# Inverse norms read through a PSUM bank, a feed-forward scale folded into its weights, and new instruction orders

## The chip, the cores and the metric

The kernel runs on one core of one Trainium2 chip. The metric is the device time of one launch in microseconds (us), the median of the runs. Names in what follows: PE is TensorE, DVE is VectorE, ACT is ScalarE, POOL is GpSimd, SP is SyncE, whose queue starts nearly all DMAs. SBUF is the working memory; PSUM is the matmul output memory, here eight banks of 128 partitions by 512 fp32 numbers.

## The reference, cut to what matters

The input `x` is four sequences of 1024 tokens with 128 features. It goes through a windowed-attention block, a global causal attention, and the same windowed-attention block again:

```python
x = x + 0.5 * ffn(layernorm(x), ...)      # first pass: 2 layers
x = x + attn(layernorm(x), W_qkv)         # global causal attention, one head of 128
x = x + 0.5 * ffn(layernorm(x), ...)      # second pass: the same 2 layers
...
def _layer(x, wqkv, qs, ksc, wo, lg, lb, w1, b1, w2, b2):
    qkv = shift_token(x) @ wqkv            # 128 -> 3 x 512, 8 heads of 64
    q = l2norm(q) * qs; k = l2norm(k) * ksc
    q, k = rotary_xpos(q, k)
    x = x + local_attention(q, k, v) @ wo  # windows of 64 keys and the 64 before
    h = shift_token(x)
    h = (h - mu) / jnp.sqrt(var + 1e-05) * lg + lb
    a, g = jnp.split(h @ w1 + b1, 2, axis=-1)
    return x + (a * gelu(g)) @ w2 + b2
```

`l2norm` divides each head's 64 numbers by the root of the sum of their squares. `lg` and `lb` are one scale and one offset per feature, `w1` is 128 x 682.

## The kernel before, in words

**Tiles.** A tile is 128 tokens. The windowed attention works on one tile of one layer at a time: 4 sequences x 8 tiles x 2 layers x 2 passes = 128 local tiles. The global attention has 32 tiles. Norms, the feed-forward part (ff) and the loads work on groups of four tiles: 32 ff groups. Two sequences (lanes 0 and 1) run at once, interleaved, and two rounds cover the four.

**One local tile.** Each step is a stage with a name, bound to an engine. PE transposes the tile (`xT`). ACT rounds the result to a short fp32 (`hi`), DVE makes the rest (`lo`). PE computes `q`, `k` and `v` into a bank each, in three matmuls of 512 columns. ACT squares q and k (`sq_q`, `sq_k`, lines 825 and 828) and copies v out. DVE multiplies q by the cosines into `rope_a` and its swapped halves by the sines into `rope_b` (`rope_q`, the pair of lines 989 and 991), and the same for k (`rope_k`). DVE sums the squares per head (`sums`, line 996). POOL adds `rope_b` to `rope_a` (`add_q`, `add_k`, line 1110), clips the 16 sums (line 1114) and raises them to the power -0.5 (`inv`, line 1116, tile `inv_norm`). DVE multiplies the 1024 columns of `rope_a` by the 16 inverse norms (`roped`, line 1004, both inputs in SBUF). PE transposes q and k (`tq`, `tk`, line 667), ACT copies them out, PE makes the scores (lines 679 and 686). DVE takes maxima (line 1010), ACT takes exponentials in eight pieces (`exp0`, `exp1`, line 851). DVE inverts the sums (`inv_sum`, line 1016), POOL multiplies all 1024 columns (`scale`, line 1122). PE transposes (`tp0`, `tp1`), ACT copies, PE multiplies with v (`mix`) and with `wo`, and DVE adds to `y` (`attend`).

**One ff group.** SP shifts tokens by four DMAs (`ff_shift`). DVE takes statistics, POOL computes the inverse deviation (`ff_rstd`, lines 1127 and 1130), DVE normalises (line 941), PE transposes (`ffT`). ACT then applies `ln_g` and `ln_b` twice, into the rounded `nT_hi` (line 866) and into the full `nT` (line 867), and DVE subtracts the two (`nT_lo`, line 1032). PE multiplies by `w1` (lines 733 to 735), ACT takes gelu, DVE multiplies (line 1039), PE multiplies by `w2` (line 743), DVE adds.

**What sets the order.** `Plan` plays the stages through in Python before the kernel is built. Each stage has a cost in ns, the stages it follows, an age and, for PE's, the banks it fills. Whenever an engine is free, it takes the ready stage with the lowest age plus the number in `BIAS`; a stage whose ACT function isn't the loaded one counts `TURN_TABLE` more. The order in which stages are taken is the program of each engine. A bank is bound to a fill in the same play, and is free again after the stage in `DRAINED_BY`: before the change, the bank of k is free after `rope_k`. On the chip each engine runs its list strictly in order and waits on semaphores.

**Before the first stage** DVE and ACT split the weights: ACT rounds `w1` (line 800), DVE subtracts (line 913), and only then does DVE take the first statistics (line 931).

## Time and profile before

| | us |
|---|---|
| median of 3 runs | 1639.91 |
| lowest, highest | 1639.22, 1640.56 |
| the profiled execution, as timed | 1641.83 |
| its span, first to last instruction | 1640.0 |

| engine | busy us | share of the span |
|---|---|---|
| PE (matmuls) | 1399.1 | 85% |
| DVE | 1314.0 | 80% |
| ACT | 1265.1 | 77% |
| POOL | 1116.4 | 68% |

Busy time is time in which an instruction of the engine runs. What an instruction loses to another engine while it already runs is part of its busy time; what it waits for before it starts is idle time, put down to the releaser. The mean granted TensorE clock was 0.957 of full speed.

### The profile page before, as it was taken

What the parts mean: (1) busy time and instruction counts of PE and PEld (TensorE: products, weight loads), DVE (VectorE), ACT (ScalarE), POOL (GpSimd) and SP (SyncE); (2) the same over time, 40 slices, a digit from 0 to 9 for tenths busy, and PEclk for the clock granted to TensorE, in tenths of its full rate; (3) what the DMA queues carried; (4) which work ended last, traced back from release to release, by engine and by line L of the source; (5) the groups of instructions that cost most, each with busy time, mean ns of one, the idle gap of its engine ahead of it and who ended that gap; (6) DMA issues with size and microseconds to landing.
All of it is one profiled execution on the core that took longest, in us unless ns stands there. A gap on an engine that the chain in (4) does not pass through costs nothing.

```text
span 1640.0 us, 40698 instructions
## 1 busy us (share of the span) xinstructions
PE 1399.1 (85%) x15216; PEld 1136.0 (69%) x15216; DVE 1314.0 (80%) x2661; ACT 1265.1 (77%) x3816; POOL 1116.4 (68%) x768
## 2 busy tenths in 40 slices
PE   1788898899989988888988888999988889898875
PEld 1667676787777777776776766777776777776764
DVE  6886978789787988878878798888986888986762
ACT  2687888777777788877979778887776778897773
POOL 3885878656754887777677679665674667886570
PEclk9899999999999999999999999999998999999988
DMA  5010111101011101112111111110100011111010
GB/s 180 20 34 21 30 34 27 30 20 25 21 24 24 34 21 34 46 27 53 28 27 44 30 46 34 27 24 20 29 23 20 21 27 28 34 40 30 21 33 20
DMA packets 68592, 53.76 MB, mean 33 GB/s; under 512 B 39216, under 2 KB 51888, under 8 KB 68400
## 3 DMA queue, kind: packets, MB, share of 16 engines
q1 hardware_dynamic: 67536, 50.05, 12.8%
q8 instruction: 125, 2.05, 0.5%
q10 hardware_dynamic: 864, 1.12, 0.2%
q14 instruction: 67, 0.55, 0.1%
HBM read 9.20 MB, written 2.10 MB: 7 GB/s over the span
## 4 chain that ended last, share of the span: by engine, by line
DVE 31%; PE 25%; POOL 15%; ACT 12%; issue 8%; SPq 4%; DMA 3%; DVEq 0%; POOLq 0%; ACTq 0%
POOL inv_norm L1116 7%; DVE rope_a L1004 5%; POOL rope_a L1110 5%; ACT probs L851 5%; DVE rope_b L991 4%; DVE rope_a L989 4%; DVE neg_max L1010 3%; PE bank L743 3%; DMA shifted<-y 3%; PE bank L667 3%; PE bank L696 2%; DVE normed L941 2%; PE bank L686 2%; PE bank L717 2%; DVE norm L996 2%
## 5 line engine op out<-in xcount | busy, mean ns | idle before, releaser
L1110 POOL TENSOR_TENSOR rope_a<-rope_a,rope_b 128x512 f32<-128x512 f32 x256 | 368.5, 1446 | 192.1 <-DVE rope_b L991 190.8
L851 ACT ACTIVATE probs<-bank,neg_max 128x128 f32<-128x128 f32 x1024 | 366.8, 385 | 80.9 <-DVE neg_max L1010 79.5
L1116 POOL TENSOR_TENSOR inv_norm<-norm,minus_half 128x16 f32<-128x16 f32 x128 | 376.6, 2942 | 10.7
L1122 POOL TENSOR_TENSOR probs<-probs,inv_sum 128x1024 f32<-128x1024 f32 x128 | 252.4, 1972 | 173.8 <-DVE inv_sum L1016 173.7
L1004 DVE TENSOR_TENSOR rope_a<-rope_a,inv_norm 128x1024 f32<-128x1024 f32 x128 | 224.2, 1751 | 41.7 <-POOL inv_norm L1116 40.4
L851 ACT ACTIVATION_READ_ACCUMULATOR probs<-bank,neg_max 128x1 f32 x1024 | 229.4, 224 | 0.0
L667 PE MATMUL bank<-ident,rope_a 128*128 128x128 f32 x1024 | 155.8, 289 | 72.6 <-DVE rope_a L1004 61.9
L989 DVE TENSOR_TENSOR rope_a<-bank,cos_t 128x512 f32<-128x512 f32 x256 | 174.2, 681 | 49.1 <-ACT squares L825 38.5
L667 PEld LDWEIGHTS bank<-ident,rope_a 128*128 128x128 f32 x1024 | 119.9, 147 | 102.0 <-DVE rope_a L1004 85.1
L659 PE MATMUL bank<-wqkv_lo,hT_hi 128*128 128x512 f32 x384 | 184.1, 479 | 7.3 <-DVE rope_b L991 2.0
L696 PE MATMUL bank<-ident,probs 128*128 128x128 f32 x1024 | 163.8, 288 | 30.5 <-POOL probs L1122 24.1
L1010 DVE TENSOR_REDUCE neg_max<-bank 128x4 f32<-128x512 f32 x256 | 169.8, 680 | 23.9 <-PE bank L686 22.8
L858 ACT ACTIVATE pT<-bank 128x512 f32<-128x512 f32 x256 | 156.6, 615 | 39.2 <-PE bank L696 38.4
L991 DVE TENSOR_TENSOR rope_b<-bank,sin_t 128x512 f32<-128x512 f32 x256 | 174.2, 680 | 0.0
L696 PEld LDWEIGHTS bank<-ident,probs 128*128 128x128 f32 x1024 | 126.7, 148 | 54.9 <-POOL probs L1122 32.2
L717 PE MATMUL bank<-wo,oT 128*128 128x128 f32 x1024 | 143.8, 285 | 16.3 <-ACT oT L862 15.0
L660 PE MATMUL bank<-wqkv_hi,hT_lo 128*128 128x512 f32 x384 | 157.0, 409 | 0.0
L661 PE MATMUL bank<-wqkv_hi,hT_hi 128*128 128x512 f32 x384 | 155.9, 406 | 0.0
L996 DVE TENSOR_REDUCE norm<-squares 128x16 f32<-128x1024 f32 x128 | 154.3, 1205 | 0.7 <-ACT squares L828 0.7
L717 PEld LDWEIGHTS bank<-wo,oT 128*128 128x128 f32 x1024 | 130.3, 196 | 32.9 <-ACT oT L862 24.9
L686 PE MATMUL bank<-kT,qT 64*64 64x128 f32 x4096 | 135.4, 271 | 0.0
L686 PEld LDWEIGHTS bank<-kT,qT 64*64 64x64 f32 x4096 | 122.7, 134 | 9.3 <-issue 0.8
(119 smaller groups left out, 3008.9 us busy)
## 6 DMA issues: line engine op xcount, KB each, us to landing
v_even<-v_odd SPq DMA_DIRECT2D x240, 128.0 KB, 2.3
shifted<-y SPq DMA_DIRECT2D x32, 128.0 KB
shifted<-y SPq DMA_DIRECT2D x32, 112.0 KB
y<-in_x SPq DMA_DIRECT2D x8, 256.0 KB, 6.2
x<-in_x SPq DMA_DIRECT2D x8, 256.0 KB, 5.4
out_x<-x SPq DMA_DIRECT2D x8, 256.0 KB, 2.5
probs<-in_wqkv SPq DMA_DIRECT2D x1, 768.0 KB, 6.4
pT<-in_wqkv SPq DMA_DIRECT2D x1, 768.0 KB, 8.1
```

Of the source, the lines that this page charges most:

```text
L667: mm = pe.transpose(b[:, c * P:(c + 1) * P], rope_a[:, k % RING, j * INNER + c * P:j * INNER + (c + 1) * P], ident[:, :])
L686: mm = pe.matmul(pair[h][64 * win:64 * win + 64, c * P:(c + 1) * P], qT[r, k % RING, c, win * 64:win * 64 + 64], q.kT[r, c, k0:k0 + 2 * WI ...
L696: mm = pe.transpose(b[:, c * P:(c + 1) * P], probs[:, shared_slot("local", s, m), h * PAIRS + c, :], ident[:, :])
L717: mm = pe.matmul(b[:, 0:D], oT[:, k % RING, c, :], wo[:, lay, c, :], start=(c == 0), stop=(c == PAIRS - 1))
L851: ins = act.activation(probs[:, shared_slot("local", s, m), i, :], b[:, c * P:(c + 1) * P], ACT.Exp, bias=neg_max[:, k % RING, i:i + 1], s ...
L989: dve.tensor_tensor(rope_a[:, k % RING, cols].rearrange("p (h d) -> p h d", h=HEADS), b[:, :].rearrange("p (h d) -> p h d", h=HEADS), cos, ...
L991: ins = dve.tensor_tensor(rope_b[:, cols].rearrange("p (h a d) -> p h a d", h=HEADS, a=2), b[:, :].rearrange("p (h a d) -> p h a d", h=HEA ...
L1004: dve.tensor_tensor(rows, rows, inv, ALU.mult).then_inc(roped_ready, 1)
L1010: dve.tensor_reduce(neg_max[:, k % RING, h * PAIRS:(h + 1) * PAIRS], b[:, :].rearrange("p (c k) -> p c k", c=PAIRS), AX.X, ALU.max, negate ...
L1110: pool.tensor_tensor(rope_a[:, k % RING, cols], rope_a[:, k % RING, cols], rope_b[:, cols], ALU.add).then_inc((added_q, added_k)[j], 1)
L1116: pool.tensor_tensor(inv_norm[:, k % RING, :], norm2[:, k % RING, :], minus_half[:, :], ALU.pow).then_inc(inv_norm_ready, 1)
L1122: pool.tensor_tensor(probs[:, slot, :, :], probs[:, slot, :, :], inv, ALU.mult).then_inc(probs_ready, 1)
```

## The change

It has three parts.

1. **Inverse norms through the bank of k.** A new stage `inv_out` on ACT copies the 16 inverse norms of a tile into the first 16 columns of the bank that held k, after DVE's `rope_k` has read it (it waits on `products_k` and `inv_norm_ready`). `roped` waits on the new semaphore `inv_in_bank`, and reads the inverse norms from that bank in place of SBUF. The bank is now free only after `roped`. POOL's `inv` waits for the `inv_out` of two tiles before, to overwrite its SBUF slot.
2. **Scale and offset of the ff norm.** Before the first stage, DVE multiplies `w1` by `ln_g` (two instructions of 128x725), ACT rounds that product and DVE makes its rest; PE multiplies `ln_b` by `w1` in 12 one-column matmuls, and DVE adds the result to `b1`. In each ff group ACT then only copies the transposed rows into `nT_hi` once; the second activation and the tile `nT` are gone, and `nT_lo` is the bank minus `nT_hi`, so the bank of `ffT` is free after `nT_lo`.
3. **Orders.** Costs in `Plan` are new, stages in the list `LOCKED` are made longer in the play where DVE and POOL would run them at once, and `BIAS` holds other numbers for nearly every stage. Each engine's list comes out in another order.

The diff, cut to its core:

```diff
+        add("inv_out", s, m, "ACT", 110, [("inv", s, m), ("rope_k", s, m)], age)
+        add("roped", s, m, "DVE", 1160, [("inv_out", s, m), ("add_q", s, m), ("add_k", s, m)], age)
...
-        add("nT", s, f, "ACT", 1350, [("ffT", s, f)], age)
+        add("nT", s, f, "ACT", 490, [("ffT", s, f)], age)
...
+                if key[0] in LOCKED:
+                    cost += max(0, ports["POOL" if e == "DVE" else "DVE"] - now)
+                    ports[e] = now + cost
...
-        "scale": 2, "scores": -2.25, "sq_k": -1, "tk": -1, "tp0": 1.25, "tq": -2, "up1": -1.5, "up2": 0.25, "v": 2,
+        "scale": 4.25, "scores": -2.75, "sq_k": -1.5, "sq_q": 0.25, "store": 5, "sums": -0.25, "tk": -1, "tp0": 1.25,
...
+LOCKED = ("i_norm", "ff_norm", "g_norm", "pass_out", "add_q", "add_k", "scale")
-DRAINED_BY = {"xT": "lo", "q": "rope_q", "k": "rope_k", "v": "v_out", "tq": "qT", "tk": "kT", "s0": "exp0", "s1": "exp1",
+DRAINED_BY = {"xT": "lo", "q": "rope_q", "k": "roped", "v": "v_out", "tq": "qT", "tk": "kT", "s0": "exp0", "s1": "exp1",
...
             for lay in range(LAYERS):
-                act.activation(w1_hi[:, lay, :], w1_raw[lay], ACT.Copy).then_inc(rounded, 1)
+                act.wait_ge(w1_gain_ready, lay + 1)
+                act.activation(w1_hi[:, lay, :], w1_gained[lay], ACT.Copy).then_inc(rounded, 1)
...
+                if stage == "inv_out":
+                    act.wait_ge(products_k, k + 1)
+                    act.wait_ge(inv_norm_ready, k + 1)
+                    act.activation(bank("k", s, m)[:, 0:2 * HEADS], inv_norm[:, k % RING, :], ACT.Copy).then_inc(inv_in_bank, 1)
...
-                    act.activation(nT_hi[:, :], b[:, :], ACT.Identity, bias=ln_b[:, lay:lay + 1], scale=ln_g[:, lay:lay + 1])
-                    ins = act.activation(nT[:, :], b[:, :], ACT.Identity, bias=ln_b[:, lay:lay + 1], scale=ln_g[:, lay:lay + 1])
+                    act.activation(nT_hi[:, :], b[:, :], ACT.Copy).then_inc(nT_ready, 1)
...
-            for lay in range(LAYERS):
-                split_rest(w1_lo[:, lay, :], w1_raw[lay], w1_hi[:, lay, :], LAYERS + lay + 1)
-            dve.wait_ge(loaded, 16 * LOADS)
+            for lay in range(LAYERS):
+                dve.tensor_scalar(w1_gained[lay], w1_raw[lay], ln_g[:, lay:lay + 1], None, ALU.mult).then_inc(w1_gain_ready, 1)
+            dve.wait_ge(bias_sums, 1)
+            biases = b1[:, :, :, :].rearrange("p l a c -> p (l a c)")
+            dve.tensor_tensor(biases, banks[0][:, 0:LAYERS * 2 * N_CHUNKS], biases, ALU.add).then_inc(set_up, 1)
+            for lay in range(LAYERS):
+                split_rest(w1_lo[:, lay, :], w1_gained[lay], w1_hi[:, lay, :], LAYERS + lay + 1)
...
-                    dve.wait_ge(inv_norm_ready, k + 1)
-                    inv = inv_norm[:, k % RING, :].unsqueeze(2).to_broadcast([P, 2 * HEADS, HEAD_D])
+                    dve.wait_ge(inv_in_bank, k + 1)
+                    inv = bank("k", s, m)[:, 0:2 * HEADS].unsqueeze(2).to_broadcast([P, 2 * HEADS, HEAD_D])
                     rows = rope_a[:, k % RING, :].rearrange("p (h d) -> p h d", d=HEAD_D)
                     dve.tensor_tensor(rows, rows, inv, ALU.mult).then_inc(roped_ready, 1)
...
-                    dve.tensor_tensor(nT_lo[:, :], nT[:, :], nT_hi[:, :].bitcast(fp32), ALU.subtract).then_inc(nT_lo_ready, 1)
+                    dve.tensor_tensor(nT_lo[:, :], bank("ffT", s, m)[:, :], nT_hi[:, :].bitcast(fp32), ALU.subtract).then_inc(nT_lo_ready, 1)
...
                 if stage == "inv":
                     pool.wait_ge(summed, k + 1)
+                    if k >= RING:
+                        pool.wait_ge(inv_in_bank, k - RING + 1)
```

How the lists move is shown at one tile, the 28th local tile of lane 1's run, in the middle of the program. In these rows the line number is followed by the instruction, what it writes and reads, and the size.

POOL around that tile's power (`inv`), which is the second line of 1116 here, before:

```order
L1110 TENSOR_TENSOR rope_a<-rope_a,rope_b 128x512 x2
L1114 TENSOR_SCALAR norm<-norm 128x16
L1116 TENSOR_TENSOR inv_norm<-norm,minus_half 128x16
L1122 TENSOR_TENSOR probs<-probs,inv_sum 128x1024
L1110 TENSOR_TENSOR rope_a<-rope_a,rope_b 128x512 x2
L1114 TENSOR_SCALAR norm<-norm 128x16
L1116 TENSOR_TENSOR inv_norm<-norm,minus_half 128x16
L1122 TENSOR_TENSOR probs<-probs,inv_sum 128x1024
```

and after, where line 1138 is the add, 1144 the clip, 1146 the power and 1152 the scaling (the tile's power is the second of 1146):

```order
L1144 TENSOR_SCALAR norm<-norm 128x16
L1146 TENSOR_TENSOR inv_norm<-norm,minus_half 128x16
L1138 TENSOR_TENSOR rope_a<-rope_a,rope_b 128x512
L1152 TENSOR_TENSOR probs<-probs,inv_sum 128x1024
L1138 TENSOR_TENSOR rope_a<-rope_a,rope_b 128x512
L1144 TENSOR_SCALAR norm<-norm 128x16
L1146 TENSOR_TENSOR inv_norm<-norm,minus_half 128x16
L1138 TENSOR_TENSOR rope_a<-rope_a,rope_b 128x512 x2
```

Before, both adds of a tile stand ahead of its power, and the scaling of another tile right behind it. After, the add of k stands behind the power. Over the program the power is ahead of `add_k` in 1 of 128 tiles before and in 117 after; the instruction right behind a power is a scaling in 62 tiles before and in 14 after, and `add_k` of the same tile in 92 after.

DVE around that tile's `roped` (line 1004), before:

```order
L989 TENSOR_TENSOR rope_a<-bank,cos_t 128x512
L991 TENSOR_TENSOR rope_b<-bank,sin_t 128x512
L996 TENSOR_REDUCE norm<-squares 128x16
L1044 TENSOR_TENSOR y<-bank,y 128x512
L1016 RECIPROCAL inv_sum<-row_sum 128x8
L1004 TENSOR_TENSOR rope_a<-rope_a,inv_norm 128x1024
L989 TENSOR_TENSOR rope_a<-bank,cos_t 128x512
```

and after, where 1019 is the sine product of the other lane's q, 1050 is `attend`, 1038 the maxima, 996 to 1005 are `lo`, 1032 is `roped` and 1044 is `inv_sum`:

```order
L1019 TENSOR_TENSOR rope_b<-bank,sin_t 128x512
L1050 TENSOR_TENSOR y<-bank,y 128x128
L1038 TENSOR_REDUCE neg_max<-bank 128x4 x2
L996 TENSOR_TENSOR hT_lo<-bank,hT_hi 64x128
L1001 TENSOR_TENSOR hT_lo<-bank,hT_hi 64x127
L1005 TENSOR_TENSOR hT_lo<-bank,hT_hi 64x1
L996 TENSOR_TENSOR hT_lo<-bank,hT_hi 64x128
L1001 TENSOR_TENSOR hT_lo<-bank,hT_hi 64x127
L1005 TENSOR_TENSOR hT_lo<-bank,hT_hi 64x1
L1032 TENSOR_TENSOR rope_a<-rope_a,bank 128x1024
L959 BN_STATS stats_ff<-shifted 128x6 x4
```

Ahead of `roped` there now stand more instructions of other tiles, and it reads a bank. `sums` of a tile is ahead of its `rope_k` in 8 of 128 tiles before and in all 128 after.

ACT around that tile's `inv_out` (line 855), which has no counterpart before; 875 is a quartet of exponentials, 848 a square, 882, 886, 858 and 863 are copies out of banks:

```order
L882 ACTIVATE pT<-bank 128x512
L875 ACTIVATE probs,row_sum<-bank,neg_max 128x128 x4
L855 ACTIVATE bank<-inv_norm 128x16
L848 ACTIVATE squares<-bank 128x512
L875 ACTIVATE probs,row_sum<-bank,neg_max 128x128 x4
L886 ACTIVATE oT<-bank 128x512
```

The copy stands between two quartets of the other lane, so these stand behind its wait. Over the program ACT's list holds 99 changes between the exponential and the gelu table before, and 83 after.

## Rows read from the trace of the kernel before

**Rows 1.** Page, part 1: each engine, busy us, share, instructions.

```profile
PE 1399.1 (85%) x15216; PEld 1136.0 (69%) x15216; DVE 1314.0 (80%) x2661; ACT 1265.1 (77%) x3816; POOL 1116.4 (68%) x768
```

**Rows 2.** Windows: stretch, length, busy per engine, PEclk, DMA share, GB/s.

```profile
400.00:600.00 200.00, 179.83 (x1875) 144.62 (x1879) 166.48 (x363) 155.23 (x469) 135.16 (x92) 0.97 0.11 26
```

**Rows 3.** Page, part 4: the chain that ended last, by engine and by line.

```profile
DVE 31%; PE 25%; POOL 15%; ACT 12%; issue 8%; SPq 4%; DMA 3%; DVEq 0%; POOLq 0%; ACTq 0%
POOL inv_norm L1116 7%; DVE rope_a L1004 5%; POOL rope_a L1110 5%; ACT probs L851 5%; DVE rope_b L991 4%; DVE rope_a L989 4%; DVE neg_max L1010 3%; PE bank L743 3%; DMA shifted<-y 3%; PE bank L667 3%; PE bank L696 2%; DVE normed L941 2%; PE bank L686 2%; PE bank L717 2%; DVE norm L996 2%
```

**Rows 4.** Groups by form: shapes xcount | busy, mean ns | idle before, releasers.

```profile
L1116 POOL TENSOR_TENSOR inv_norm<-norm,minus_half 128x16 f32<-128x16 f32 x128 | 376.6, 2942 | 10.7
L1110 POOL TENSOR_TENSOR rope_a<-rope_a,rope_b 128x512 f32<-128x512 f32 x256 | 368.5, 1446 | 192.1 <-DVE rope_b L991 190.8
...
L1122 POOL TENSOR_TENSOR probs<-probs,inv_sum 128x1024 f32<-128x1024 f32 x128 | 252.4, 1972 | 173.8 <-DVE inv_sum L1016 173.7
...
L1004 DVE TENSOR_TENSOR rope_a<-rope_a,inv_norm 128x1024 f32<-128x1024 f32 x128 | 224.2, 1751 | 41.7 <-POOL inv_norm L1116 40.4 <-issue 0.7
...
L834 ACT ACTIVATE qT<-bank 128x512 f32<-128x512 f32 x128 | 78.2, 611 | 62.9 <-PE bank L667 62.5
...
L877 ACT ACT_TABLE_LOAD x50 | 64.2, 1283 | 12.0 <-PE bank L735 11.2
L851 ACT ACT_TABLE_LOAD x45 | 57.7, 1283 | 0.8
L941 DVE TENSOR_SCALAR normed<-shifted,mean_var_ff,rstd_ff 128x128 f32<-128x128 f32 x128 | 55.5, 495 | 4.6 <-POOL rstd_ff L1130 4.6
...
L1032 DVE TENSOR_TENSOR nT_lo<-nT,nT_hi 128x512 fp32r<-128x512 f32 x32 | 25.3, 792 | 7.0 <-ACT nT L867 6.8
L866 ACT ACTIVATE nT_hi<-bank,ln_b,ln_g 128x512 fp32r<-128x512 f32 x32 | 25.2, 787 | 28.6 <-PE bank L723 28.5
L867 ACT ACTIVATE nT<-bank,ln_b,ln_g 128x512 f32<-128x512 f32 x32 | 25.1, 783 | 0.0
```

**Rows 5.** Single lines: instruction xcount: duration min/median/max, first and last start.

```profile
L1004 DVE TENSOR_TENSOR rope_a<-rope_a,inv_norm x128: 1171/1388/2830, 42.2 to 1593.5; 128x1024 f32<-128x1024 f32 x128
...
L1110 POOL TENSOR_TENSOR rope_a<-rope_a,rope_b x256: 1260/1282/2811, 35.6 to 1588.5; 128x512 f32<-128x512 f32 x128
...
L989 DVE TENSOR_TENSOR rope_a<-bank,cos_t x256: 631/681/693, 34.2 to 1587.0; 128x512 f32<-128x512 f32 x128
...
L1032 DVE TENSOR_TENSOR nT_lo<-nT,nT_hi x32: 635/693/2137, 137.1 to 1624.4; 128x512 fp32r<-128x512 f32 x32
...
L819 ACT ACTIVATE hT_hi<-zero_col x16: 201/202/203, 104.8 to 1577.9; 64x1 fp32r<-64x1 f32 x16
```

**Rows 6.** Timeline of the shown tile: start, us, engine, line, operation [idle before].

```profile
801.35 0.67 DVE L991 TENSOR_TENSOR rope_b<-bank,sin_t 128x512 f32<-128x512 f32 x1
...
803.66 2.93 POOL L1116 TENSOR_TENSOR inv_norm<-norm,minus_half 128x16 f32<-128x16 f32 x1
...
806.56 1.90 POOL L1122 TENSOR_TENSOR probs<-probs,inv_sum 128x1024 f32<-128x1024 f32 x1
...
806.73 2.81 DVE L1004 TENSOR_TENSOR rope_a<-rope_a,inv_norm 128x1024 f32<-128x1024 f32 x1 [1.83 <-POOL inv_norm L1116]
```

**Rows 7.** Waits of PE: waiting line <- releaser: us in total, times, longest.

```profile
PE bank L733 <- DVE nT_lo L1032: 17.1, 10, 2.7
...
PE bank L667 <- DVE rope_b L991: 5.4, 6, 2.4
PE bank L696 <- DVE rope_b L991: 4.5, 9, 1.0
```

**Rows 8.** Timeline of the start: start, us, engine, line, operation.

```profile
19.96 1.51 ACT L800 ACTIVATE w_hi<-rope_a 128x725 fp32r<-128x725 f32 x2 [0.41 <-DMA rope_a<-in_w]
...
22.65 1.74 DVE L913 TENSOR_TENSOR w_lo<-rope_a,w_hi 128x725 fp32r<-128x725 f32 x2
24.47 0.87 DVE L931 BATCH_NORM_STATS2 stats_input<-y 128x6 f32<-128x128 f32 x4
```

More of the change, by code:

```diff
@@ L185, in local_tile @@
         add("rope_k", s, m, "DVE", 1200, [("sq_k", s, m), of("add_k", one)], age)
[L186 to L187 removed]
+        add("add_q", s, m, "POOL", 1300, [("rope_q", s, m)], age)
+        add("add_k", s, m, "POOL", 1300, [("rope_k", s, m)], age)
         add("sums", s, m, "DVE", 1240, [("sq_k", s, m)], age)
[L189 to L190 removed]
+        add("inv", s, m, "POOL", 3290, [("sums", s, m), of("inv_out", two)], age)
+        add("inv_out", s, m, "ACT", 110, [("inv", s, m), ("rope_k", s, m)], age)
+        add("roped", s, m, "DVE", 1160, [("inv_out", s, m), ("add_q", s, m), ("add_k", s, m)], age)
         add("tq", s, m, "PE", 440, [("roped", s, m), of("scores", two)], age, ["tq"])
@@ L300, in play @@
         idle_at = {e: 0 for e in DELAY}
+        ports = {"DVE": 0, "POOL": 0}
         events, now, table = {}, 0, "exp"
@@ L635, in _ @@
             pe.wait_ge(loaded, 16 * LOADS)
+            pe.wait_ge(w1_loaded, 32)
+            for lay in range(LAYERS):
+                for part in range(2):
+                    for c, (at, _) in enumerate(HID_CHUNKS):
+                        j = (lay * 2 + part) * N_CHUNKS + c
+                        first = part * HID + at
+                        mm = pe.matmul(banks[0][:, j:j + 1], w1_raw[lay][:, first:first + P], ln_b[:, lay:lay + 1], start=True, stop=True)
+            mm.then_inc(bias_sums, 1)
             pe.wait_ge(set_up, SET_UP)
```

40 lines of the change are left out of this document (21 added, 19 removed), and 2 rows, old and new, of the table DRAINED_BY.

## The prediction

> **What bounds the kernel now.** I read the busy times first. No engine is full: PE 85%, DVE 80%, ACT 77%, POOL 68% [rows 1], and in a stretch of the middle PE is busy for 179.8 of 200 us and DVE for 166.5 [rows 2]. So the reader should see four engines that hand work to each other, none of which alone sets the pace, with PE's 1399.1 us as the floor. The chain of waits says how the end is made up: DVE 31%, PE 25%, POOL 15%, ACT 12% [rows 3]. Of single lines, POOL's power stands first with 7%, then `roped` on DVE (L1004) and POOL's adds (L1110) with 5% each.
>
> Then the durations. `roped` does the same work 128 times, yet takes 1171 ns at least, 1388 in the median and 2830 at most [rows 5], with a mean of 1751 [rows 4]. The timeline of one tile shows why [rows 6]. POOL's power ends at 806.59 (803.66 + 2.93), POOL goes on at 806.56 with a scaling of 1.90 us, DVE starts `roped` at 806.73 and ends it at 809.54, which is 1.08 us after the scaling's end at 808.46. So `roped` got nothing done while the scaling ran, and then took its bare time. It works the other way as well: POOL's add has a minimum of 1260 and a maximum of 2811 [rows 5], mean 1446 [rows 4]. The 256 cosine products, which read one input from a bank, stay between 631 and 693 ns [rows 5], under the same POOL load. The stall thus belongs to a DVE instruction with both inputs in SBUF against POOL, and in the order before, POOL's next instruction is right behind the power that `roped` waits for, so that `roped` mostly arrives second.
>
> **Part 1, the bank.** On DVE, `roped` falls to its bare time: 128 x (1.751 - 1.171) = 74 us less [rows 4, 5]. That is 33% of its 224.2 us. Its 5% of the chain is about 87 us, so about 29 us of it lie on the chain. I take 29, with 0 and 74 as ends. On POOL the adds lose at most 256 x (1.446 - 1.260) = 48 us, or 13% of 368.5 [rows 4, 5]; of their 5% of the chain that is 10. I take 10, ends 0 and 48.
>
> Does an input from a bank make `roped` slower in itself? The cosine product, with one, takes 681 ns for 512 columns in the median; `nT_lo`, with both in SBUF and as many columns, 693 [rows 5]. So the bank costs nothing that can be seen, and I add nothing. The Trainium skill ("VectorE: DVE Perf Modes", the section on the TRN2 errata) gives a DVE operation 58 cycles plus the columns from SBUF and 120 plus the columns from PSUM. As an estimate from that page, 62 cycles at 0.96 GHz are 65 ns a tile, 8 us over 128 tiles, and the forecast would be some 3 us later; the rows here don't show it.
>
> The new copy `inv_out` is not in the trace. The nearest below is a one-column copy out of SBUF at 202 ns [rows 5]; the nearest above is a 512-column copy at 611 [rows 4]. On the line between them 16 columns are 0.21 us. 128 x 0.21 = 27 us more on ACT; the ends are 26 and 78. The skill's page "ScalarE: Activation LUTs" (What ACT_TABLE_LOAD costs) gives 186 ns plus 0.833 ns a column for an activation with immediate scale and bias, as an estimate 0.20 us, and says in its walkthrough that a result goes faster to PSUM than to SBUF; by it the sum is 1 us lower.
>
> What the copy adds to a tile's way from the power to `roped` is its 0.21 us and one more handover, 0.14 in the timeline (806.59 to 806.73) [rows 6]: 0.35 us. In 92 of 128 tiles `add_k` of the same tile now stands right behind the power, `roped` waits for that one too, and its 1.26 us cover the copy. The power is on the chain some 40 times (7% of 1640 by 2.94 us) [rows 3, 4]; 28% of them open makes 11 x 0.35 = 4 us. Without the cover it is 14. Above that lies ACT's queue, a rival below.
>
> The bank of k is held from `rope_k` to `roped` now. In the shown tile that is from 802.02 to 809.54, 7.5 us [rows 6]; over 128 tiles 960 us, 7% of the 8 x 1640 that the banks have. PE's waits for `rope_b` are 5.4 and 4.5 us in the two largest lines [rows 7]: a bank is hardly ever what it waits for. I add 10 us, as if these waits came twice, with ends of 0 and 64 (0.5 us a tile).
>
> **Part 2, the feed-forward norm.** ACT loses 32 x (0.787 + 0.783) and gains 32 x 0.611 for a plain copy [rows 4]: 31 us less, nearly what `inv_out` adds, so that its busy time stays. But the second activation stood between `ffT` and `nT_lo`, and PE waits for `nT_lo` 10 times, 17.1 us [rows 7]. In those ten, 0.96 us (1.570 - 0.611) less each is 10 us. Ends 0 and 17. `nT_lo` itself loses its stalls, 5 us of DVE at most, off the chain mostly: nothing.
>
> At the start DVE multiplies `w1` first. The nearest row is the subtraction at 0.87 for the same 725 columns [rows 8]; so 2 x 0.87 = 1.7 more ahead of the first statistics, at 24.47 now, plus a short addition. ACT's first rounding (0.8) runs beside the second product. I add 2 us, ends 1 and 4. PE's 12 one-column matmuls run beside that.
>
> **Part 3, the orders.** 16 table changes fewer (99 to 83) are 16 x 1.283 = 21 us of ACT [rows 4]. ACT's 12% of the chain over its 77% busy is 16%, so 3 us. `sums` now goes ahead of `rope_k` in all tiles and the power ahead of `add_k` in 117, so the pair of `rope_k`, 2 x 0.68, lies beside the power instead of ahead of it. That can save up to 1.36 in each of the 40 passages of the chain, 54 us; but where POOL was late anyhow, `add_k` is merely moved behind the power. I take a quarter, 13 us, ends -20 (a list that fits the chip worse) and 54.
>
> **The sum.** -29 - 10 + 4 + 10 - 10 + 2 - 3 - 13 = -49, and +4 for ACT's 27 us at its 16% share: -45. The profiled execution took 1641.83 (span 1640.0), 1.9 above the median; from the median of 1639.9 the forecast is 1595.
>
> **The rivals.**
>
> *A, more: DVE sets the pace.* All DVE time that is freed counts, 74 + 5, less the 2 of the start: 1563. For it: DVE leads the chain with 31% [rows 3]. Against: PE is busier in every sense [rows 1, 2], and DVE has 326 us of idle time that the saving may just widen.
>
> *B, less: the wait changes its name.* `roped` ends earlier, but PE, at 90% in the middle [rows 2], isn't free sooner. Only the POOL and nT terms and a third of the 29 arrive, and the bank's 10 stay: -10 - 10 - 10 + 10 + 4, about -16: 1624.
>
> *C, slower: the held bank.* PE is strictly in order, so one fill that waits for `roped` holds scores, transposes and mixes of both lanes behind it. Without its own 10 us the sum is -55; over 128 tiles the point from which it decides is 55 / 128 = 0.43 us of PE waiting a tile. At 0.7 us a tile it is 90 us and 1675. ACT's queue works in the same direction: in the shown tile `inv_out` stands behind a quartet of exponentials and ahead of another one, so that a late power stops both. Against: the two rows of waits for `rope_b` sum to 9.9 us in all now [rows 7], and `roped` is shorter and closer to `rope_k` than before.
>
> *D, the bank doesn't do it.* If `roped` stalled for another reason than its second SBUF input, the 29 and 10 stay and 1634 results. Against: the cosine products never exceed 693 ns in 256 [rows 5].
>
> **How the numbers follow.** Forecast, 1575 to 1615: 0.45. A, 1545 to 1575: 0.18. B with D, 1615 to 1636.6: 0.17. Within 0.2% (1636.6 to 1643.2), where costs and gains cancel: 0.06. C, slower: 0.14. A measurement of this kernel can tell about 0.2% from no change. Faster 0.80, same 0.06, slower 0.14. The range leaves out C and the lowest 0.04 of A: 1552 to 1641.
>
> **What would show it.** Right: `roped` at 1.2 us with hardly any spread, adds near 1.28, the wait of PE for `rope_a` (the transposes) shorter, the norms at line 941 still at a mean near the 495 ns of now [rows 4], `inv_out` near 0.21. The bank term shows as PE waits for `roped` in lines that aren't its transposes; over 55 us of them would make C true. The cover shows in who releases `roped`: POOL's add mostly, ACT's copy seldom. The prediction is wrong if `roped` still spreads (D), if DVE's idle time grows by as much as its busy time shrinks (B), or if `inv_out` waits long behind the exponentials.

## The result and the profile after

The changed kernel takes 1531.87 us in the median (1526.70 to 1534.14, four runs), the kernel before 1639.94 (1639.22 to 1640.56, four runs) beside it. The ratio is 0.934, with an interval of 0.931 to 0.936. That is 108 us less, where 45 were forecast, and 20 us below the low end of the range. The profiled execution took 1533.16 us, its span 1531.4.

The page of after, parts 1 and 4, to be held against [rows 1] and [rows 3]:

```profile
PE 1369.2 (89%) x15240; PEld 1119.7 (73%) x15240; DVE 1249.3 (82%) x2664; ACT 1227.3 (80%) x3896; POOL 1043.3 (68%) x768
...
PE 31%; DVE 26%; ACT 20%; POOL 9%; issue 6%; SPq 4%; DMA 4%; POOLq 0%; DVEq 0%; ACTq 0%
ACT probs L875 7%; PE bank L763 4%; POOL inv_norm L1146 3%; DMA shifted<-y 3%; DVE norm L1024 3%; DVE rope_a L1032 3%; PE bank L687 3%; DVE rope_a L1017 3%; DVE rope_b L1019 3%; PE bank L737 3%; PE bank L728 2%; POOL rope_a L1138 2%; PE bank L706 2%; DVE neg_max L1038 2%; ACT pT L882 2%
```

DVE has lost 64.7 us of busy time and POOL 73.1. PE, which does the same products and 24 short ones at the start, has lost 29.9 as well; its mean granted clock is 0.978 instead of 0.957. All shares but POOL's have gone up, and DVE's idle time fell from 326 to 282 us, so that rival B's sign (idle time that grows as busy time shrinks) isn't there. In the chain POOL has fallen from 15% to 9%, and DVE from 31% to 26%; PE and ACT have taken their place. The same stretch of the middle as in [rows 2]:

```profile
400.00:600.00 200.00, 185.37 (x2044) 150.60 (x2036) 167.04 (x369) 163.21 (x523) 134.68 (x98) 0.98 0.12 28
```

PE is busy for 185.4 us of 200 instead of 179.8, and does more instructions in them. Its granted clock there is 0.98 instead of 0.97. In this stretch the idle time went from PE and ACT (155.2 us busy before, 163.2 after); DVE and POOL are as busy as they were, and get more done in it, since they lose less to each other. Part of the gain may lie in the clock: with 0.957 becoming 0.978 PE is busy 30 us less, and the four executions of the changed kernel run from 1534.14 us at 0.977 to 1526.70 at 0.983. No run separates this from the rest.

The groups by form, columns as in [rows 4]:

```profile
L1146 POOL TENSOR_TENSOR inv_norm<-norm,minus_half 128x16 f32<-128x16 f32 x128 | 375.6, 2935 | 10.7
...
L1138 POOL TENSOR_TENSOR rope_a<-rope_a,rope_b 128x512 f32<-128x512 f32 x256 | 326.0, 1280 | 100.9 <-DVE rope_b L1019 100.8
L1152 POOL TENSOR_TENSOR probs<-probs,inv_sum 128x1024 f32<-128x1024 f32 x128 | 243.8, 1905 | 178.4 <-DVE inv_sum L1044 178.3
...
L1032 DVE TENSOR_TENSOR rope_a<-rope_a,bank 128x1024 f32<-128x1024 f32 x128 | 154.9, 1210 | 24.6 <-POOL rope_a L1138 13.2 <-ACT bank L855 9.5 <-issue 0.8
...
L969 DVE TENSOR_SCALAR normed<-shifted,mean_var_ff,rstd_ff 128x128 f32<-128x128 f32 x128 | 55.6, 496 | 2.3 <-POOL rstd_ff L1160 2.2
L898 ACT ACT_TABLE_LOAD x42 | 53.9, 1283 | 6.9 <-PE bank L755 6.2
...
L875 ACT ACT_TABLE_LOAD x35 | 44.9, 1283 | 0.6
...
L855 ACT ACTIVATE bank<-inv_norm 128x16 f32<-128x16 f32 x128 | 26.7, 208 | 11.8 <-POOL inv_norm L1146 6.3 <-DVE rope_b L1019 5.0
...
L1060 DVE TENSOR_TENSOR nT_lo<-bank,nT_hi 128x512 fp32r<-128x512 f32 x32 | 21.7, 679 | 2.1 <-ACT nT_hi L889 2.1
...
L889 ACT ACTIVATE nT_hi<-bank 128x512 fp32r<-128x512 f32 x32 | 19.3, 604 | 24.3 <-PE bank L743 24.3
```

And the single line of `roped`, with what it waits for, columns as in [rows 5]:

```profile
L1032 DVE TENSOR_TENSOR rope_a<-rope_a,bank x128: 1162/1211/1223, 45.0 to 1484.9; 128x1024 f32<-128x1024 f32 x128
...
  POOL rope_a L1138: 13.2, 13
  ACT bank L855: 9.5, 9
```

The local steps came out as forecast. `roped` takes between 1162 and 1223 ns, instead of 1171 to 2830, and of the 74 us that could go 224.2 - 154.9 = 69 went. The adds have a mean of 1280 ns, as they had where nothing stalled them. `inv_out` takes 208 ns (0.21 had been read off two other copies). The feed-forward norms of line 969 keep their mean, 496 ns instead of 495; their form is untouched. `roped` is released 13 times by POOL's add and 9 times by ACT's copy, so the copy isn't as seldom the last as I thought. Table loads: 42 + 35 in these two lines, 50 + 45 before; 84 in all, 100 before.

The waits of PE, for the transposes and for a bank of k or q (waiting line <- releaser: us, times, longest):

```profile
PE bank L687 <- DVE rope_a L1032: 26.3, 28, 3.0
...
PE bank L670 <- DVE rope_b L1019: 4.6, 3, 1.9
PE bank L679 <- DVE rope_b L1019: 4.1, 7, 1.0
...
PE bank L699 <- DVE rope_a L1032: 0.4, 1, 0.4
```

In the kernel before, the first of them was:

```profile
PE bank L667 <- DVE rope_a L1004: 61.9, 51, 6.3
```

It has gone from 61.9 to 26.3 us. The sign that the prediction named for rival C is PE waiting for `roped` in lines that aren't its transposes, over 55 us of it. There is one such wait, 0.4 us (line 699). The waits for `rope_b` haven't grown either, 4.6 us in the largest line against 5.4 in [rows 7].

The start, against [rows 8]:

```profile
22.89 1.11 DVE L948 TENSOR_SCALAR squares<-rope_a,ln_g 128x725 f32<-128x725 f32 x2
...
25.36 0.17 DVE L951 TENSOR_TENSOR b<-bank,b 128x12 f32<-128x12 f32 x1 [1.36 <-PE bank L654]
25.45 1.73 DVE L934 TENSOR_TENSOR w_lo<-squares,w_hi 128x725 fp32r<-128x725 f32 x2
27.21 0.87 DVE L959 BATCH_NORM_STATS2 stats_input<-y 128x6 f32<-128x128 f32 x4
```

The first statistics start at 27.21 instead of 24.47: 2.7 us later, forecast 2 with ends of 1 and 4. The products take 1.11 for the two of them, less than the 1.74 taken. But DVE then waits 1.36 us for PE's one-column matmuls, which I had put beside the products at no cost.

### The profile page after: what moved, and what is told of

Read it like the earlier page. It is cut to its first block, busy times and chain, and to the rows that moved or that the text cites. A ratio compares the mean times of both kernels' runs of the same rounds, so it can differ in the third digit from the quotient of the medians.

```text
span 1531.4 us, 41083 instructions
## 1 busy us (share of the span) xinstructions
PE 1369.2 (89%) x15240; PEld 1119.7 (73%) x15240; DVE 1249.3 (82%) x2664; ACT 1227.3 (80%) x3896; POOL 1043.3 (68%) x768
## 4 chain that ended last, share of the span: by engine, by line
PE 31%; DVE 26%; ACT 20%; POOL 9%; issue 6%; SPq 4%; DMA 4%; POOLq 0%; DVEq 0%; ACTq 0%
ACT probs L875 7%; PE bank L763 4%; POOL inv_norm L1146 3%; DMA shifted<-y 3%; DVE norm L1024 3%; DVE rope_a L1032 3%; PE bank L687 3%; DVE rope_a L1017 3%; DVE rope_b L1019 3%; PE bank L737 3%; PE bank L728 2%; POOL rope_a L1138 2%; PE bank L706 2%; DVE neg_max L1038 2%; ACT pT L882 2%
## 5 line engine op out<-in xcount | busy, mean ns | idle before, releaser
L1138 POOL TENSOR_TENSOR rope_a<-rope_a,rope_b 128x512 f32<-128x512 f32 x256 | 326.0, 1280 | 100.9 <-DVE rope_b L1019 100.8
L1152 POOL TENSOR_TENSOR probs<-probs,inv_sum 128x1024 f32<-128x1024 f32 x128 | 243.8, 1905 | 178.4 <-DVE inv_sum L1044 178.3
L687 PE MATMUL bank<-ident,rope_a 128*128 128x128 f32 x1024 | 149.8, 283 | 28.2 <-DVE rope_a L1032 26.3
L1032 DVE TENSOR_TENSOR rope_a<-rope_a,bank 128x1024 f32<-128x1024 f32 x128 | 154.9, 1210 | 24.6 <-POOL rope_a L1138 13.2
L716 PE MATMUL bank<-ident,probs 128*128 128x128 f32 x1024 | 155.6, 277 | 15.2 <-POOL probs L1152 6.8
L681 PE MATMUL bank<-wqkv_hi,hT_hi 128*128 128x512 f32 x384 | 154.9, 403 | 0.0
L737 PE MATMUL bank<-wo,oT 128*128 128x128 f32 x1024 | 140.3, 281 | 9.3 <-ACT oT L886 8.8
L716 PEld LDWEIGHTS bank<-ident,probs 128*128 128x128 f32 x1024 | 120.1, 142 | 38.6 <-issue 14.8
```

What stands on the lines that cost most here:

```text
L687: mm = pe.transpose(b[:, c * P:(c + 1) * P], rope_a[:, k % RING, j * INNER + c * P:j * INNER + (c + 1) * P], ident[:, :])
L716: mm = pe.transpose(b[:, c * P:(c + 1) * P], probs[:, shared_slot("local", s, m), h * PAIRS + c, :], ident[:, :])
L737: mm = pe.matmul(b[:, 0:D], oT[:, k % RING, c, :], wo[:, lay, c, :], start=(c == 0), stop=(c == PAIRS - 1))
L1032: dve.tensor_tensor(rows, rows, inv, ALU.mult).then_inc(roped_ready, 1)
L1138: pool.tensor_tensor(rope_a[:, k % RING, cols], rope_a[:, k % RING, cols], rope_b[:, cols], ALU.add).then_inc((added_q, added_k)[j], 1)
L1152: pool.tensor_tensor(probs[:, slot, :, :], probs[:, slot, :, :], inv, ALU.mult).then_inc(probs_ready, 1)
```

## The experiments

A median of its own stands with each run; the kernel before, run beside them, took 1640.38 us in e1 to e4, 1639.37 in e5 to e8, 1638.35 in e9 to e12 and 1639.21 in e13 and e14. These medians differ by up to 2 us, so a difference between runs of two of these groups, or between a run and the changed kernel's 1531.87, is uncertain by about that much. e1, e2, e4 and the changed kernel have the same lists and the same banks.

### First: one part taken back at a time

The forecast had the size wrong by a factor of two, so the first question is which part brings the surplus. Two theories stood against each other: O, that the new orders bring most of it, and M, that the multiplication's stall does. e1 takes back the bank's use alone. The copy stays, the bank stays held, the lists stay; only the read goes back to SBUF, and with it POOL's power waits for `roped` of two tiles before instead of the copy.

```diff
-inv = bank("k", s, m)[:, 0:2 * HEADS].unsqueeze(2).to_broadcast([P, 2 * HEADS, HEAD_D])
+inv = inv_norm[:, k % RING, :].unsqueeze(2).to_broadcast([P, 2 * HEADS, HEAD_D])
...
-pool.wait_ge(inv_in_bank, k - RING + 1)
+pool.wait_ge(roped_ready, k - RING + 1)
```

> The changed kernel with its lists and banks, the copy and the held bank kept; only roped reads its inverse norms from SBUF again (and POOL's power waits for roped two tiles back instead of the copy). It has two SBUF inputs, so it can stall against POOL. Theory O (the new lists are most of the 108 us): the stall comes back on some tiles only, because add_k and not a scaling now stands behind the power; 20 to 35 us more, 1552 to 1567. Theory M (the stall itself was most of it, since each one delays two engines): 60 us more or above, 1592 or later.

1574.41 us, ratio 0.960 (0.958 to 0.962): 42.5 more than after, which neither theory had named. The engines and the group of `roped` in e1:

```profile
PE 1372.8 (88%) x15240; PEld 1115.6 (71%) x15240; DVE 1295.4 (83%) x2664; ACT 1230.1 (78%) x3896; POOL 1105.3 (70%) x768
...
L1032 DVE TENSOR_TENSOR rope_a<-rope_a,inv_norm 128x1024 f32<-128x1024 f32 x128 | 195.5, 1527 | 30.0 <-POOL rope_a L1138 23.9 <-ACT bank L855 4.4 <-issue 0.8
```

and PE's wait for it:

```profile
PE bank L687 <- DVE rope_a L1032: 49.2, 49, 3.0
```

The stall is back, though smaller than in the kernel before, 195.5 us instead of 224.2. 195.5 - 154.9 = 40.6 us more of `roped` came with 42.5 us more of the kernel. They didn't come alone: POOL's busy time rose by 62.0 us (1105.3 against 1043.3); its adds alone took 348.1 us against 326.0. The 42.5 are close to the 39 forecast for the stall (29 + 10), but the forecast had them as 29 of 74 plus a part of POOL's; here the time is as long as the whole of a smaller excess. PE's wait, 49.2 us against the 26.3 of after, shows 23 of the 42.

e2 keeps the new lists and takes back both new data paths: no `inv_out`, the bank of k is free on the chip after `rope_k` (the lists and the binding of banks are still those of a plan that holds it), and the feed-forward norm's scale and offset are applied in two activations again.

```diff
-    act.activation(bank("k", s, m)[:, 0:2 * HEADS], inv_norm[:, k % RING, :], ACT.Copy).then_inc(inv_in_bank, 1)
...
-"k": roped_ready
+"k": products_k
...
-act.activation(nT_hi[:, :], b[:, :], ACT.Copy).then_inc(nT_ready, 1)
+act.activation(nT_hi[:, :], b[:, :], ACT.Identity, bias=ln_b[:, lay:lay + 1], scale=ln_g[:, lay:lay + 1])
+ins = act.activation(nT[:, :], b[:, :], ACT.Identity, bias=ln_b[:, lay:lay + 1], scale=ln_g[:, lay:lay + 1])
```

> The new lists and bank assignment with the data path of before: no copy through the bank, roped from SBUF, k's bank free after rope_k, both activations of the ff norm, w1 not scaled. Theory O: 1560 to 1580, most of the gain. Theory M: 1610 to 1640. A third outcome, that lists made for the new data path are bad for the old one, would be over 1640.

1592.59 us, ratio 0.971 (0.970 to 0.973). The new lists alone, on the old data paths, are worth 47.8 us. The forecast gave them 16.

e3 is the mirror of it: both new data paths, with the old table, the old costs of POOL's steps and without the planner's rule that lets DVE and POOL exclude each other.

```diff
-add("inv", s, m, "POOL", 3290, [("sums", s, m), of("inv_out", two)], age)
+add("inv", s, m, "POOL", 3220, [("sums", s, m), of("inv_out", two)], age)
...
-                if key[0] in LOCKED:
-                    cost += max(0, ports["POOL" if e == "DVE" else "DVE"] - now)
-                    ports[e] = now + cost
...
-BIAS = {"add_k": 1.5, "add_q": 2.5, "attend": -3.75, "down": 3.5, "exp0": 1.5, "exp1": 0.5, "ffT": -1.5,
+BIAS = {"down": 1.75, "exp0": 1, "exp1": 0.5, "ffT": 0.75, "ff_add": -0.25, "ff_norm": 1, "ff_rstd": 1,
```

> Both new data paths (bank and folded norm), but the planner with the costs and BIAS of before and without the list LOCKED; the new stage inv_out is planned with no bias. My sum gave these two parts about 30 us without the 16 of the orders: 1605 to 1615. Theory O: there or later. Theory M: 1550 to 1575.

1658.63 us, ratio 1.011 (1.010 to 1.013): slower than before, although `roped` runs bare there. The page of e3, parts 1 and 4, and its largest waits (waiting line <- releaser: us, times, longest):

```profile
PE 1408.6 (85%) x15240; PEld 1147.7 (69%) x15240; DVE 1246.7 (75%) x2664; ACT 1256.8 (76%) x3916; POOL 1044.7 (63%) x768
...
PE 32%; DVE 24%; ACT 21%; issue 7%; POOL 6%; SPq 5%; DMA 4%; DVEq 0%; POOLq 0%; ACTq 0%
```

```profile
POOL probs L1146 <- DVE inv_sum L1038: 209.6, 63, 13.0
POOL rope_a L1132 <- DVE rope_b L1013: 194.0, 108, 7.6
DVE inv_sum L1038 <- ACT probs L869: 73.2, 53, 3.0
```

DVE and POOL do as little work as after. What grew is their idle time: POOL's adds wait 194.0 us for `rope_b` where they wait 100.8 in the changed kernel, and its scaling 209.6 us for the sums' inverse against 178.3. The 127 us from e3 to after come from the plan of the same work, its order and its binding of banks, with 20 table loads fewer on ACT.

e4 is after without the fold alone, as in the last lines of e2's diff.

> The changed kernel with its lists, but the ff norm's scale and offset applied by two activations again and w1 as given. My terms: 10 us for PE's waits, less the 2 of the start, 6 to 14 us later: 1538 to 1546. If ACT were near the bound (31 us of its time come back), 1555 or later.

1550.87 us, ratio 0.946 (0.944 to 0.948): the fold is worth 19.0 us, its 2.7 at the start already taken off, where 8 were forecast. e2 against e1, where the copy and the held bank come in together with the fold, gives 18.2. With e2 and e4 the gain falls into three steps, each from one kernel to the next: lists 47.8, bank 41.7, fold 19.0; together 108.5. The split holds for this order of steps; with the data paths first, the first step is e3's loss.

### Second: what the stall and a single turn are worth

e5 asks for the price of the stall in the kernel before, with its lists. A multiplication by 1 with one input takes `roped`'s place, its sum over the columns goes to a spare column. The kernel thus leaves out the inverse norms; it prices the stall and computes something else.

```diff
-dve.tensor_tensor(rows, rows, inv, ALU.mult).then_inc(roped_ready, 1)
+dve.tensor_scalar(rope_a[:, k % RING, :], rope_a[:, k % RING, :], 1.0, None, ALU.mult, ALU.add,
+                  accum_out=spare[:, k:k + 1]).then_inc(roped_ready, 1)
```

> The kernel before, all lists, banks and waits as they were, but roped passes rope_a through one instruction with a single input (a multiplication by one that also writes a sum), so it leaves out the inverse norms. It should last as long as roped does bare, near 1.2 us, without a stall against POOL. It prices the stall alone under the old lists. My chain share said 29 + 10 us: 1600. Theory S (the stall is worth what it is under the new lists, 42): 1598. Theory F (the old lists were fitted to the stall and can't use the time): 1625 to 1640. Were roped to stay spread up to 2.8 us, it is the write port or another thing, not the second input.

1571.66 us, ratio 0.959 (0.957 to 0.961): 67.7 less than before, by this alone. The engines, the group and the single line in e5:

```profile
PE 1376.5 (87%) x15216; PEld 1126.5 (72%) x15216; DVE 1241.9 (79%) x2789; ACT 1257.5 (80%) x3816; POOL 1050.1 (67%) x768
...
L1005 DVE TENSOR_SCALAR_CACHE_REDUCE rope_a<-rope_a 128x1024 f32<-128x1024 f32 x128 | 154.9, 1210 | 34.8 <-POOL inv_norm L1118 33.2 <-issue 0.7
...
L1005 DVE TENSOR_SCALAR_CACHE_REDUCE rope_a<-rope_a x128: 1166/1210/1222, 42.1 to 1528.4; 128x1024 f32<-128x1024 f32 x128
L1005 DVE DVE_READ_ACCUMULATOR rope_a<-rope_a x128: 73/83/85, 43.3 to 1529.5; 128x1 f32 x128
```

The multiplication doesn't stall, 1222 ns at most, under the same load from POOL. So it takes the second SBUF input for this operation to stall; rival D is out. 224.2 - 154.9 = 69.3 us less in the multiplication, and 66.3 less on POOL, gave 67.7, even though each is followed by a read of the sum that DVE did not have before (128 x 83 ns = 10.6 us).

Then the turns that the forecast had picked out. e6 puts the power back behind `add_k` of its tile, in the 92 tiles in which it stands right ahead of it:

```diff
 ORDER = plan.order
+turns = {(s, m): i for i, (stage, s, m) in enumerate(ORDER["POOL"]) if stage == "inv"}
+for (s, m), i in turns.items():
+    pair = ORDER["POOL"][i:i + 2]
+    if pair[-1] == ("add_k", s, m):
+        ORDER["POOL"][i:i + 2] = pair[::-1]
```

> The changed kernel with one swap in POOL's list: in the 92 tiles where add_k stands right behind the power, it stands ahead of it again. Banks and all other lists are as changed. If the early power is what the new lists are worth most by, 40 us or more are lost (1570 to 1600); by my quarter of the passages about 13 to 20 (1545 to 1552); if it is only one of many moves, under 10.

1648.96 us, ratio 1.005 (1.003 to 1.007): 117 us more than after. e7 puts `sums` back behind `rope_k`:

```diff
 ORDER = plan.order
+dve = ORDER["DVE"]
+for s, m in LOCAL:
+    i, j = dve.index(("sums", s, m)), dve.index(("rope_k", s, m))
+    if i < j:
+        dve.insert(j, dve.pop(i))
```

> The changed kernel with one move in DVE's list: in all 128 tiles sums stands right behind rope_k again, so that the power starts two products (1.36 us) later. If the tile's way from the squares to roped decides, 30 us or more (1560 to 1600); by my term 13: 1545; if the lists have slack there, 1532 to 1538.

1722.61 us, ratio 1.050 (1.048 to 1.052): 191 us more than after. The first and the third of the largest waits of e6, and then the first two of e7:

```profile
POOL rope_a L1143 <- DVE rope_b L1024: 272.8, 131, 6.7
...
ACT bank L860 <- POOL inv_norm L1151: 156.5, 87, 4.9
```

```profile
POOL norm L1149 <- DVE norm L1029: 311.0, 116, 8.2
ACT bank L860 <- POOL inv_norm L1151: 163.8, 90, 7.4
```

In both kernels ACT's copy, strictly in order, waits for a late power, 157 and 164 us in all, and POOL waits for DVE. In the new lists each of these turns carries more than the whole change. At this point it looked as if I had undersized a real gain of the two moves, which the last two runs took back.

e8 keeps the new table, with the old costs and without the planner's rule; e12 is the other half, the old table with the new costs and the rule. Their diffs are the two halves of e3's.

> Both data paths and the new BIAS, but the costs of before for POOL's stages and no list LOCKED in the planner. If the costs with the lock matter by themselves, 30 us or more are lost (1560 to 1600); if the numbers in BIAS do it, 1535 to 1550. Where BIAS and costs only fit each other, any change of either loses much, 1580 or later.

> Both data paths and the new costs with LOCKED, but the BIAS of before. With e8 (new BIAS, old costs: 1622) and e3 (both old: 1659) it splits the 127 us. If the costs with the lock carry the gain whatever the BIAS, 1590 or less. If BIAS and costs only work together, 1630 to 1670.

e8: 1622.33 us (0.989, 0.986 to 0.991); e12: 1626.89 us (0.993, 0.992 to 0.995). From e3's 1658.63 the table alone takes off 36 us and costs and rule alone 32, both together 127. Neither half carries it; most of the gain needs both.

### Third: is it ACT's queue, and what does the held bank cost

e9 is e6's swap put on e2, where ACT has no copy that could wait.

> The kernel of e2 (new lists, data path of before, no inv_out) with the swap of e6: the power behind add_k in POOL's list in the 92 tiles. In e6 the swap cost 117 us, and ACT waited 156 us for the power in inv_out. If ACT's blocked queue was the price, the swap costs little here, under 25 us: 1593 to 1617. If the early power itself carries the new lists, it costs 80 or more again: 1670 and later.

1681.46 us, ratio 1.026 (1.024 to 1.028): 88.9 more than e2. The largest wait, and the one of `roped`:

```profile
POOL rope_a L1127 <- DVE rope_b L1008: 265.8, 123, 6.5
...
DVE rope_a L1021 <- POOL inv_norm L1135: 71.6, 60, 4.3
```

ACT's queue is thus not the reason, or only for the smaller part of e6's 117. It could be more than the 28 us between the two, since in e9 the stall grows as well: `roped` is busy 216.7 us there and 196.0 in e2. At the price found below for the stall, some 68 of the 89 us remain for the swap. What both share is POOL idle for 266 to 273 us before its adds.

e10 measures rival C's mechanism: e5, with the bank of k held until the multiplication, in the planner as on PE.

```diff
-DRAINED_BY = {"xT": "lo", "q": "rope_q", "k": "rope_k", "v": "v_out", "tq": "qT", "tk": "kT", "s0": "exp0", "s1": "exp1",
+DRAINED_BY = {"xT": "lo", "q": "rope_q", "k": "roped", "v": "v_out", "tq": "qT", "tk": "kT", "s0": "exp0", "s1": "exp1",
...
-"k": products_k
+"k": roped_ready
```

> The kernel of e5 (old costs and BIAS, roped with one input and no stall, inverse norms left out) with one thing more: the planner and PE hold the bank of k until roped. No copy, no fold. e5 took 1571.7, and e3, which holds the bank too, 1658.6. If the held bank is what the old numbers can't bear (rival C in the plan instead of on the chip), 1640 to 1680. If it costs what I gave it, 10: 1582. If it is nothing, the copy or the handover is the cause: under 1580.

1620.15 us, ratio 0.989 (0.988 to 0.991): 48.5 more than e5. This isn't the hold alone. With another entry in `DRAINED_BY` the plan is played anew, and all five lists and the banks come out otherwise than in e5: 1379 of PE's 1696 stages stand at another place, and ACT has 14 table loads more. e10 prices the hold together with the plan that the old numbers make of it; a held bank under e5's own lists wasn't tried. e11, planned anew as well, is the kernel before with part 1 whole (copy, read from the bank, hold) and nothing else, planned with the old numbers.

> The kernel before with part 1 alone: inv_out, the bank held, roped from the bank; costs and BIAS of before, the ff norm as before. If e3's slowness is all from this part, it is e3 without the gain of the fold: 1660 to 1685. If the new data path only disturbs lists that were searched for another one, any such kernel lands somewhere between 1590 and 1680, and the fold can even have made e3 slower: below 1658. My sum gave part 1 alone 1615.

1661.44 us, ratio 1.014 (1.011 to 1.018): 23.1 slower than the kernel before beside it, which took 1638.35. Under the old numbers part 1 is a loss, as rival C had it. The stall's -67.7 and e10's +48.5 leave 42 us to the +23.1 of e11; the copy, its handover and one more change of plan are all in these 42 us, and no run takes them apart. Under the new numbers copy and hold together cost almost nothing. From e2 to e4 the bank is put in and the stall goes, 41.7 us; from e1 to after, with copy and hold on both sides, the stall alone goes, 42.5. The difference is 0.8 us, within the uncertainty of these medians. Both pairs have lists that were planned with the copy and the hold; what lists without either could reach isn't known.

### Last: the two moves in the old lists

If `sums` ahead of `rope_k` and the power ahead of `add_k` were good in themselves, the kernel before must gain by them.

```diff
 ORDER = plan.order
+dve, gp = ORDER["DVE"], ORDER["POOL"]
+for s, m in LOCAL:
+    i, j = dve.index(("sums", s, m)), dve.index(("rope_k", s, m))
+    if i > j:
+        dve.insert(j, dve.pop(i))
+    i, j = gp.index(("inv", s, m)), gp.index(("add_k", s, m))
+    if i > j:
+        gp.insert(j, gp.pop(i))
```

> The kernel before with two moves in its lists and nothing else: sums right ahead of rope_k in DVE's list, and the power right ahead of add_k in POOL's, in all tiles where they stood behind. If an early power is good by itself, 30 us or more are gained: 1610 or less. If it only pays in lists that were made for it (e6 and e9 then show the harm of a list that no longer fits, and not the worth of the move), 1625 to 1680.

> The same two moves in the kernel of e5 (lists of before, roped with one input, no stall, inverse norms left out; 1571.7). If the move is good by itself where no stall hides it, 1540 or less. If it only pays in lists made for it, 1560 to 1610.

e13, on the kernel before: 1667.71 us, ratio 1.018 (1.015 to 1.021), 28.5 slower. e14, on e5: 1626.05 us, ratio 0.991 (0.989 to 0.993), 54.4 slower than e5. The moves hurt the old lists as their undoing hurts the new ones, and this although they take a third of the stall away: the excess of `roped` falls from 69.3 us to 46.4 in e13. `roped` in e13 and in e14:

```profile
L1012 DVE TENSOR_TENSOR rope_a<-rope_a,inv_norm 128x1024 f32<-128x1024 f32 x128 | 201.1, 1571 | 22.0 <-POOL rope_a L1118 16.8 <-issue 4.5
```

```profile
L1013 DVE TENSOR_SCALAR_CACHE_REDUCE rope_a<-rope_a 128x1024 f32<-128x1024 f32 x128 | 154.7, 1209 | 18.9 <-POOL rope_a L1120 13.4 <-issue 5.0
```

With e13 and e14 there are four pairs of kernels that differ in the stall and little else. The rows of e4 and e2, for the second pair of the table:

```profile
L1020 DVE TENSOR_TENSOR rope_a<-rope_a,bank 128x1024 f32<-128x1024 f32 x128 | 154.7, 1209 | 24.3 <-POOL rope_a L1126 13.7 <-ACT bank L847 8.9 <-issue 0.8
```

```profile
L1016 DVE TENSOR_TENSOR rope_a<-rope_a,inv_norm 128x1024 f32<-128x1024 f32 x128 | 196.0, 1531 | 28.2 <-POOL rope_a L1122 20.5 <-issue 6.7
```

| pair (stalled, bare) | `roped` busy, us | excess | POOL busy, us | less | time, us | difference |
|---|---|---|---|---|---|---|
| before, e5 | 224.2, 154.9 | 69.3 | 1116.4, 1050.1 | 66.3 | 1639.4, 1571.7 | 67.7 |
| e2, e4 | 196.0, 154.7 | 41.3 | 1111.0, 1047.1 | 63.9 | 1592.6, 1550.9 | 41.7 |
| e1, after | 195.5, 154.9 | 40.6 | 1105.3, 1043.3 | 62.0 | 1574.4, 1531.9 | 42.5 |
| e13, e14 | 201.1, 154.7 | 46.4 | 1099.3, 1046.5 | 52.8 | 1667.7, 1626.1 | 41.7 |

Between 0.90 and 1.05 us of time for each microsecond of the excess of `roped`, under three different sets of lists (e1, e2, e4 and after share one). The pair of e2 and e4 has the copy and the hold in it, the pairs with e5 and e14 the reads of the sums. Each pair frees POOL too, by 0.98 to 1.53 us for each microsecond of time. The difference in time follows the excess on DVE more closely than the one on POOL, but no run frees one engine and not the other, so how the price divides between them isn't shown.

## Why the prediction was wrong, and where it was right

**What bounds the kernel.** "Four engines that hand work to each other" holds: e6, e7 and e9 make the kernel up to 191 us longer with the same work. PE's busy time stays below the kernel's in all runs, but as a floor it isn't fixed: it went from 1399.1 to 1369.2 us as the granted clock rose.

**Part 1, the stall.** The cause was right: e1 changes the source of this one input and nothing else in `roped`, e5 takes the input away, and both times the stall comes or goes with it. An input from a bank doesn't stall. The weight was wrong in kind. "5% of the chain is about 87 us, so about 29 us of it lie on the chain" prices the stall at 40%; the four pairs price it at 90 to 105%, with POOL's share of it included. The sum of 39 came out near the 42.5 of e1 by luck: under the new lists less of the stall was left to take than the trace of before showed (41 us of excess instead of 69), since they keep DVE's `roped` out of POOL's way: 73 of 128 start while an add or a scaling of POOL runs before, 44 in e1. In the old lists the same term would have been 68. The 10 for POOL's adds was undersized like it: they lost 42.5 us of busy time (368.5 to 326.0), and the pairs hold this in their price. Why a stall counts in full, when about 40% of it is on the chain, is argued and not shown: while `roped` stalls, all that stands behind it on DVE stands too, and the chain that ends last shows one way through only. PE's own waits for the transposes show about half of it (23 of 42.5 between e1 and after).

The rival estimate from the Trainium skill ("VectorE: DVE Perf Modes", the TRN2 errata), 65 ns a tile more for an input from PSUM, isn't in the rows: `roped` takes at least 1171 ns with both inputs from SBUF [rows 5] and at least 1162 with one from the bank. The measurement decides; there were no 3 us to add.

**Part 1, copy and hold.** +4 for the handover, +10 for the bank and +4 for ACT's copies make 18; measured is about 1, the difference of two differences, in lists planned for them. This step failed by its size. Under the old numbers the hold and the plan that it forces cost 48.5 us (e10). The waits of the old lists for `rope_b` tell of neither: the price of holding a bank depends on the plan in which it is held.

**Part 2.** -8 with the start, measured -19. The start's +2 is +2.7. The rest of the term is then about 22 instead of 10; I had counted only the ten passages in which PE waited for `nT_lo`. From e4 to after these waits fall from 10.3 to 3.0 us, and `nT_lo` itself from 31.0 to 21.7 us of DVE. "`nT_lo` itself loses its stalls, 5 us of DVE at most, off the chain mostly: nothing" looks like the same error as with `roped`. ACT's 31 us less may count as well. How the 22 split between these wasn't tried.

**Part 3, the step that failed.** "I take a quarter, 13 us" and 3 for the table changes, against 47.8 (e2) on the old paths, and 127 (e3 against after) on the new. Both the mechanism and the size were off. The two moves that I priced don't make lists good by themselves: e13 and e14 put them into the old lists and lose 28 and 54 us, while e6 and e7 take one of them out of the new lists and lose 117 and 191. Table and costs pay only together (e8, e12). My ends of -20 and 54 held the 47.8, but the sum took the middle of it. What in the new lists is worth 47.8 on the old paths stays open: the fewer table changes, 16 x 1.283 = 21 us of ACT, the avoided stalls of `roped` (69 - 41 = 28 us, which at the price of the table above would be more than half of it) and the turns of PE weren't tried apart. In terms of the sum, where 45 was forecast and 108.5 measured, the orders brought 32 more than their term, part 1 as a whole 21 more (41.7 against 39 - 18) and part 2 11 more.

**The range.** Its low end, 1552, came from the cases' own ranges. Rival A took all freed DVE time in full, 1563, but in place of the orders and of PE's waits for `nT_lo`, and not beside them. The case in which the stall counts in full and the orders bring more than a quarter as well wasn't among the rivals, and it is what came: 42 + 48 + 19. B and D did not come. C did not come for this kernel either; that part 1 can cost more than it gives is true of e11.

## What to carry to other kernels

Where two engines stall each other and their queues feed the others, price the stall by the whole excess in busy time of the stalled instruction, (mean - bare mean) x count. That is what four pairs of runs of this one kernel gave, with the other engine's relief included; the share of the chain of waits underpriced it by a factor of more than two. Lists of instructions, and the numbers that make them, are one fit to their kernel: price new lists by running them with the old data path, and the other way round. One move or two at once cost 28 to 191 us in either set of lists, and a data path planned with the old numbers (e11, e3) can look like a loss when with new ones it is a gain.
